# The first four score units from unstacked 64-row parts, products with zeros on TensorE, and an earlier load of the second batch

## The edit

The scores of units 0 to 3 of block 0 are made by direct_scores, for both heads of a query tile at once, from the unstacked parts: three products (high by high, low by high, high by low) with 64 rows each, where the stacked form has two products with 128 rows. For block 0 the halves of Q get buffers of their own (xl2r and w1r, which are used later for the MLP), so that they wait for no copy. Every half has its own semaphore. TensorE runs products of a tensor of zeros before the first transposes (12), after the first direct scores (8) and after the second (8). The rotary tables are loaded in two pieces, K's first, and the second sequence of x is loaded before the copies to the stacked tensors instead of after them.

```diff
@@ -66,6 +66,7 @@
 WB_GROUP = 2
 WB_GROUPS = PAIRS // WB_GROUP
 ROUTES = 8
+DIRECT = 4
 PV_TILES = BLOCKS * TILES
 PV_BUFS = 4
 BLOCK_FILLS = 2 * UNITS + TILES
@@ -122,6 +123,7 @@
         xl2 = sb("xl2", [P, HALF])
         xl2r = sb("xl2r", [P, 2, HALF], F32R)
         w1r = sb("w1r", [P, 2, HID], F32R)
+        zeros = kst[1][0][:, 0:HALF]
         hb = [sb(f"hb{i}", [P, HALF]) for i in range(2)]
         th = [sb(f"th{i}", [P, HALF]) for i in range(2)]
         act2 = sb("act2", [P, CHUNKS, HALF])
@@ -166,14 +168,14 @@
 
 
         x_loaded = [sem(f"x_loaded{b}") for b in range(BATCH)]
-        x_first, ident_loaded, tab_loaded = sem("x_first"), sem("ident_loaded"), sem("tab_loaded")
+        x_first, ident_loaded, tab_loaded = sem("x_first"), sem("ident_loaded"), [sem(f"tab_loaded{i}") for i in range(2)]
         aw_loaded, wo_loaded, cw_loaded, moe_loaded = (sem(n) for n in (
             "aw_loaded", "wo_loaded", "cw_loaded", "moe_loaded"))
-        consts_set = sem("consts_set")
+        consts_set, zeros_set = sem("consts_set"), sem("zeros_set")
 
         st1_done, var1_done, rstd1_done, xn1_done = sem("st1_done"), sem("var1_done"), sem("rstd1_done"), sem("xn1_done")
         proj_filled, proj_drained, hi_done, lo_done = sem("proj_filled"), sem("proj_drained"), sem("hi_done"), sem("lo_done")
-        stacked = [sem(f"stacked{i}") for i in range(2)]
+        stacked = [sem(f"stacked{i}") for i in range(QK)]
 
         scores_ready, max_done, exp_done = sem("scores_ready"), sem("max_done"), sem("exp_done")
         pv_filled, pv_drained, wo_drained = sem("pv_filled"), sem("pv_drained"), sem("wo_drained")
@@ -204,9 +206,23 @@
             if not (isinstance(value, int) and value <= 0):
                 eng.wait_ge(s, value)
 
-        def stacked_by(n, i):
-
-            return 16 * 2 * HEADS * (2 * n + i // 2)
+        def parts_of(n, i):
+
+            return (parts[0], parts[1], xl2r, w1r)[i] if n == 0 else parts[i % 2]
+
+        def stacked_by(n):
+
+            return 16 * 2 * HEADS * n
+
+        def parts_free(eng, n, i):
+
+            if i >= 2 and n > 0:
+                eng.wait_ge(stacked[i - 2], stacked_by(n + 1))
+            elif n == 1:
+                eng.wait_ge(stacked[i], stacked_by(1))
+                eng.wait_ge(stacked[2], stacked_by(1))
+            elif n > 1:
+                eng.wait_ge(stacked[i + 2], stacked_by(n))
 
         def xcols(n, tile, tiles):
 
@@ -238,7 +254,9 @@
             sp.dma_start(x[:, HT * D:TILES * D], x_v[0, :, HT * D:TILES * D]).then_inc(x_loaded[0], 16)
             sp.dma_start(ident[:], ident_in).then_inc(ident_loaded, 16)
             sp.dma_start(aw[:], a_w[0]).then_inc(aw_loaded, 16)
-            sp.dma_start(tab[:], tables).then_inc(tab_loaded, 16)
+            for kind in (1, 0):
+                sp.dma_start(tab[:, kind], tables[:, kind]).then_inc(tab_loaded[kind], 16)
+            sp.dma_start(x[:, TILES * D:2 * TILES * D], x_v[1]).then_inc(x_loaded[1], 16)
 
             def stack(n, par, i):
 
@@ -247,12 +265,12 @@
                 after(sp, scores_ready, UNITS * (n - 1))
                 for h in range(HEADS):
                     for low in range(2):
-                        src, to = parts[i % 2][h * DH:(h + 1) * DH], slice(low * DH, (low + 1) * DH)
+                        src, to = parts_of(n, i)[h * DH:(h + 1) * DH], slice(low * DH, (low + 1) * DH)
                         if i < 2:
                             src, dst = src[:, low, :], kst[par][h][to, cols]
                         else:
                             dst = qst[par][h][to, :, cols]
-                        sp.dma_start(dst.bitcast(F32), src.bitcast(F32)).then_inc(stacked[i % 2], 16)
+                        sp.dma_start(dst.bitcast(F32), src.bitcast(F32)).then_inc(stacked[i], 16)
 
             def spread_weights(g):
 
@@ -279,7 +297,7 @@
             for i in range(QK):
                 stack(0, 0, i)
 
-            for b in range(1, BATCH):
+            for b in range(2, BATCH):
                 sp.dma_start(x[:, b * TILES * D:(b + 1) * TILES * D], x_v[b]).then_inc(x_loaded[b], 16)
             sp.dma_start(wo[:], wo_w[0]).then_inc(wo_loaded, 16)
             sp.dma_start(cw[:], c_w[0]).then_inc(cw_loaded, 16)
@@ -323,14 +341,34 @@
 
         @block.tensor
         def _(pe):
+            def warm_up(count):
+
+                for _ in range(count):
+                    nc.tensor.matmul(mcb[:], zeros[:, 0:P], zeros[:], start=True, stop=True)
+
+            def direct_scores(t):
+
+                if t == 0:
+                    pe.wait_ge(lo_done, 3)
+                else:
+                    pe.wait_ge(exp_done, 2 * t)
+                for kh in range(2):
+                    for ql, kl in ((0, 0), (1, 0), (0, 1)):
+                        for h in range(HEADS):
+                            rows = slice(h * DH, (h + 1) * DH)
+                            last = nc.tensor.matmul(sc[h][:, kh * HALF:(kh + 1) * HALF], xl2r[rows, ql, t * P:(t + 1) * P],
+                                                    parts[kh][rows, kl, :], start=(ql, kl) == (0, 0), stop=kl == 1)
+                            if kh == 1 and kl == 1:
+                                last.then_inc(scores_ready, 1)
+
             def scores(n, par, u):
 
                 h, qt, unit = u % HEADS, u // HEADS, UNITS * n + u
-                if u == 0:
-                    pe.wait_ge(stacked[0], stacked_by(n + 1, 0))
-                    pe.wait_ge(stacked[1], stacked_by(n, 2))
+                if u == (DIRECT if n == 0 else 0):
+                    for i in range(3):
+                        pe.wait_ge(stacked[i], stacked_by(n + 1))
                 if u == UNITS // 2:
-                    pe.wait_ge(stacked[1], stacked_by(n + 1, 0))
+                    pe.wait_ge(stacked[3], stacked_by(n + 1))
 
                 for low in range(2):
                     for kh in range(2):
@@ -454,7 +492,11 @@
                 for u in range(UNITS):
                     transpose_probs(n, u, 0)
                     transpose_probs(n, u, 1)
-                    if u + 2 < UNITS:
+                    if n == 0 and u + 2 < DIRECT:
+                        if u % 2 == 1:
+                            direct_scores(u // 2 + 1)
+                            warm_up(8)
+                    elif u + 2 < UNITS:
                         scores(n, par, u + 2)
                     elif has_a:
                         scores(n + 1, 1 - par, u + 2 - UNITS)
@@ -473,11 +515,14 @@
                     for item in items[len(early):]:
                         stage_c(n - 1, *item)
 
+            pe.wait_ge(zeros_set, 1)
+            warm_up(12)
             pe.wait_ge(ident_loaded, 16)
             for i in range(A_FILLS):
                 stage_a(0, i)
-            for u in range(2):
-                scores(0, 0, u)
+            direct_scores(0)
+            pe.wait_ge(proj_drained, 6)
+            warm_up(8)
             for n in range(BLOCKS):
                 iteration(n, n % 2, n + 1 < BLOCKS, n > 0)
 
@@ -586,8 +631,10 @@
             def round_hi(n, i):
 
                 act.wait_ge(proj_drained, A_FILLS * n + 3 + i)
-                after(act, stacked[i % 2], stacked_by(n, i))
-                nc.scalar.copy(parts[i % 2][:, 0, :], qkf[i % 2][:]).then_inc(hi_done, 1)
+                parts_free(act, n, i)
+                if n == 1:
+                    act.wait_ge(scores_ready, DIRECT)
+                nc.scalar.copy(parts_of(n, i)[:, 0, :], qkf[i % 2][:]).then_inc(hi_done, 1)
 
             def norm2(n, half):
                 act.wait_ge(mlp_filled, C_FILLS * n + C_IDX["tx", half, 0] + 1)
@@ -766,8 +813,9 @@
 
             def qk_low(n, i):
                 dve.wait_ge(hi_done, QK * n + i + 1)
-                after(dve, stacked[i % 2], stacked_by(n, i))
-                nc.vector.tensor_tensor(parts[i % 2][:, 1, :], qkf[i % 2][:], parts[i % 2][:, 0, :].bitcast(F32), ALU.subtract).then_inc(lo_done, 1)
+                parts_free(dve, n, i)
+                to = parts_of(n, i)
+                nc.vector.tensor_tensor(to[:, 1, :], qkf[i % 2][:], to[:, 0, :].bitcast(F32), ALU.subtract).then_inc(lo_done, 1)
 
             def v_out(n, par, half):
                 dve.wait_ge(proj_filled, A_FILLS * n + 2 + QK + half + 1)
@@ -1081,6 +1129,7 @@
                     if not has_a:
                         prepare_first(u)
                     if not has_c and u in (9, 10):
+                        dve.wait_ge(stacked[3], stacked_by(1))
                         split_w1(0, u == 10)
                     if has_c and u == UNITS - 1:
                         gelu(n - 1, 1, CHUNKS - 1)
@@ -1097,6 +1146,7 @@
                     if has_c and u == UNITS - 1:
                         mlp_out(n - 1, 1)
 
+            nc.vector.memset(zeros[:].bitcast(F32), 0.0).then_inc(zeros_set, 1)
             nc.vector.memset(epsneg[:], -0.5).then_inc(consts_set, 1)
             for half in range(2):
                 dve.wait_ge((x_first, x_loaded[0])[half], 16)
```

(6 more changed lines are left out.)

## What the kernel has to compute

```python
xl = _ln(x, ln1_g, ln1_b)
q = (xl @ wq + bq).reshape(b_, s_, NH, DPH)      # NH = 2 heads of DPH = 64
k = (xl @ wk + bk).reshape(b_, s_, NH, DPH)
v = (xl @ wv + bv).reshape(b_, s_, NH, DPH)
qk = _apply_rotary(jnp.concatenate([q, k], axis=-2), sinu)
q, k = jnp.split(qk, 2, axis=-2)
q = q / math.sqrt(DPH)
probs = jax.nn.softmax(jnp.einsum('bqhd,bkhd->bhqk', q, k), axis=-1)
att = jnp.einsum('bhqk,bkhd->bqhd', probs, v).reshape(b_, s_, h_)
```

## Baseline

| what | before |
|---|---|
| time, median of 3 runs | 781.73 us (780.0 to 783.12) |
| profiled execution, time | 782.19 us |
| its span in the profile | 780.4 us |
| busy share of the span: TensorE matmul, weight load | 94%, 75% |
| busy share: VectorE, ScalarE, GpSimd | 67%, 64%, 9% |
| chain that ended last: TensorE, ScalarE, VectorE, DMA | 82%, 6%, 5%, 1% |
| one maximum over 128 x 1024 (L737), one exponential (L571), mean | 1219 ns, 1129 ns |
| one load of a stacked Q part (256 KB), of a K part (128 KB), issue to landing, median | 4.7 us, 2.4 us |

### Its profile

How to read it: one execution, slowest core, us unless ns; L and a number is a source line. 1 busy time by engine, 2 the same in 40 slices (tenths; PEclk the granted TensorE clock), 3 DMA queues, 4 the chain that set the end, 5 groups by cost and what they waited for, 6 DMA issues and landing times.

```text
span 780.4 us, 14979 instructions
## 1 busy us (share of the span) xinstructions
PE 737.0 (94%) x5600; PEld 583.3 (75%) x5600; DVE 524.9 (67%) x1295; ACT 503.2 (64%) x966; POOL 71.9 (9%) x134
## 2 busy tenths in 40 slices
PE   5499999999999999999999999989999999999995
PEld 3377778887887788788778878868776776666663
DVE  4357576676658676664966666587559869877775
ACT  2377676869778785977787597669735554444432
POOL 1010110100001010000001000011001111010001
PEclk9699999999999999999999999999999999999998
DMA  4904202400510240052024004400052353444550
GB/s 124 278 8 113 51 1 55 109 1 2 141 37 2 55 108 5 2 123 68 2 55 108 1 3 105 138 16 14 1 110 53 72 137 82 103 97 116 123 123 28
DMA packets 29208, 54.09 MB, mean 69 GB/s; under 512 B 4176, under 2 KB 4816, under 8 KB 29008
## 3 DMA queue, kind: packets, MB, share of 16 engines
q1 hardware_dynamic: 29136, 53.13, 27.9%
HBM read 25.59 MB, written 2.36 MB: 36 GB/s over the span
## 4 chain that ended last, share of the span: by engine, by line
PE 82%; ACT 6%; DVE 5%; issue 3%; DMA 1%; POOL 1%; SPq 0%; DVEq 0%; POOLq 0%; ACTq 0%
PE sc L337 13%; PE sc L489 11%; PE mcb L420 8%; PE ob L349 7%; PE tb L360 7%; PE ob L513 7%; PE tb L349 7%; PE ob L360 6%; PE mcb L414 5%; PE mab L381 3%; ACT prob L571 3%; PE mcb L402 2%; PE mab L385 1%; PE mcb L407 1%; ACT pt L563 1%
## 5 line engine op out<-in xcount | busy, mean ns | idle before, releaser
L737 DVE TENSOR_REDUCE nmax<-sc 128x1 f32<-128x1024 f32 x128 | 156.0, 1219 | 127.9 <-PE sc L337 127.5
L337 PE MATMUL sc<-kst,qst 128*128 128x512 f32 x512 | 153.0, 422 | 9.4 <-DMA qst<-parts 9.4
L571 ACT ACTIVATE prob<-sc,nmax 128x1024 f32<-128x1024 f32 x128 | 144.5, 1129 | 18.7 <-DVE nmax L737 18.7
L563 ACT COPY pt<-ob 128x512 f32<-128x512 f32 x128 | 76.1, 594 | 63.4 <-PE ob L349 62.7
L489 PE MATMUL sc<-kst,qst 128*128 128x512 f32 x256 | 104.6, 490 | 0.0
L337 PEld LDWEIGHTS sc<-kst,qst 128*128 128x128 f32 x512 | 88.6, 193 | 21.3 <-DMA qst<-parts 9.6
L349 PE MATMUL ob<-ident,prob 128*128 128x128 f32 x512 | 79.9, 279 | 8.5 <-ACT att L577 4.7
L563 ACT COPY pt<-tb 128x512 f32<-128x512 f32 x128 | 75.8, 592 | 15.9 <-PE tb L349 15.9
L349 PE MATMUL tb<-ident,prob 128*128 128x128 f32 x512 | 81.1, 281 | 4.5 <-ACT pt L563 2.4
L489 PEld LDWEIGHTS sc<-kst,qst 128*128 128x128 f32 x256 | 48.0, 188 | 35.2 <-issue 29.5
L349 PEld LDWEIGHTS ob<-ident,prob 128*128 128x128 f32 x512 | 57.4, 142 | 21.6 <-ACT prob L571 8.0
(11 more groups left out here) (121 smaller groups left out, 1067.8 us busy)
## 6 DMA issues: line engine op xcount, KB each, us to landing
qst<-parts SPq DMA_DIRECT2D x64, 256.0 KB, 4.7
kst<-parts SPq DMA_DIRECT2D x64, 128.0 KB, 2.4
wb<-wrow SPq DMA_DIRECT2D x32, 256.0 KB, 4.8
prob<-wrow SPq DMA_DIRECT2D x32, 256.0 KB, 6.6
xn<-x_in SPq DMA_DIRECT2D x8, 256.0 KB, 6.1
out<-pt SPq DMA_DIRECT2D x8, 256.0 KB, 6.8
x<-x_in SPq DMA_DIRECT2D x3, 512.0 KB, 5.6
cw<-c_w SPq DMA_DIRECT2D x2, 515.0 KB, 4.9
```

The source lines that it names most:

```text
L337: last = nc.tensor.matmul(sc[h][:, kh * HALF:(kh + 1) * HALF], qst[par][h][:, low, qt * P:(qt + 1) * P], kst[par][h][:, kh * HALF:(kh + 1) ...
L563: nc.scalar.copy(ptile(n, u // HEADS)[:, h, 4 * fill:4 * fill + 4, :], pvbank(k)[:].rearrange("p (k c) -> p k c", c=P)).then_inc(pv_draine ...
L571: nc.scalar.activation(prob[h][:], sc[h][:], ACT.Exp, bias=nmax[:, u % 4:u % 4 + 1], accum_out=rowsum[:, par, u:u + 1]).then_inc(exp_done, 1)
L737: nc.vector.tensor_reduce(nmax[:, u % 4:u % 4 + 1], sc[h][:], AX.X, ALU.max, negate=True).then_inc(max_done, 1)
```

## Measured

The kernel now needs 1.0% less time.

| what | before | after |
|---|---|---|
| time, median | 781.82 us (7 runs, 780.0 to 783.18) | 773.63 us (7 runs, 771.95 to 777.13) |
| ratio of the times, 95% interval | | 0.9898 [0.9884, 0.9912] |
| profiled execution: time, span | 782.19, 780.4 us | 774.02, 772.2 us |
| TensorE: busy, share of the span | 737.0 us, 94% | 740.7 us, 96% |
| start of the first scores | 28.44 us | 18.59 us |

The account below looks back on a forecast made before the run. TensorE's waiting in the first 40 us was taken as the bound: 8.8 us from the wait for stacking and 2.5 to 3 us from faster projections, together 9 to 12, taken as 10.7, giving 771 us (767 to 775.5).

Parts of the forecast that it names:

- A shift at the start reaches the end: Behind block 0's start TensorE is nearly always busy (94% of the span), so an earlier start ends the kernel similarly earlier.
- The term of the wait: Block 0's start: no wait for stacking; direct scores after about 19 us, unit 2's transposes about 30.6 us, 8.8 us sooner.
- The step that failed: the first zero products: Before the projections: if 12 zero products bring the clock up, the chain up to Q is 2.5 to 3 us shorter.
- The later zero products: Behind the direct scores: zero products fill gaps, at up to 2 us of TensorE if they run slowly.
- The earlier load of x: At the start: a risk that it delays the copies, one part of the slower case of about 787 us.

## Afterwards

### Why the prediction was right about the gain and its cause, and wrong about the zero products

The main cause is that the first scores are made from the unstacked parts (the direct scores) and no longer wait for the copies to the stacked tensors. TensorE had stood 9.41 us in front of them, and its scores now start at 18.59 instead of 28.44 us. With the direct scores undone alone (and the later zero products that stand behind them), the kernel took 780.97 us, 0.999 of the time before, although the separate buffers, the earlier load and the first zero products were all there. The change as a whole takes 773.63 us, against 781.82 us before. The clock is a smaller cause: with stacked scores and 44 zero products that keep it up through the wait, the kernel took 779.07 us, still 5.4 us more than the changed one, of which up to 0.8 us is the delay that the 44 products themselves cause, an estimate from the trace.

**A shift at the start reaches the end.** The forecast said that behind block 0's start TensorE is almost always busy, so that what is won there is kept. It held: the distance between the two executions is 8.65 us at the maxima of unit 4, 8.60 us at 485 us and 8.2 us at the end. The missing 0.45 us is lost at one later wait, at about 515 us, behind which the clock was lower in the execution after the change. The execution without the first zero products met a faster clock there (0.66 us for the four transposes, as before the change), and its distance stayed: 8.16 us in block 0, 8.14 us at the last unit.

**The term of the wait.** Forecast: direct scores at about 19 us, unit 2's transposes at about 30.6 us, 8.8 us sooner. Measured: 18.59 us, 30.76 us, and 8.64 us sooner, but with the help of the first zero products, which have a term of their own. Without these the values are 19.07 us and 31.23 us, so the wait is worth 8.2 us (39.40 less 31.23), with the later zero products that keep the clock up behind it. The forecast took 1.4 to 2.8 us for 12 products with 64 rows, and they took 1.67 us: from start to the next instruction 1.60 us, or 0.133 us each, against 0.23 us for a score product with 128 rows and the same 512 columns (four of them take 0.92 us of the chain of work that ended last). The two heads' products lie in different halves of the rows, and by this time they overlap. The Trainium skill (page "TensorEngine Tiling (Array Packing)", section "Theoretical Speedup") states up to 2 times for a contraction of at most 64; 0.23 over 0.133 is 1.7 times here. The other side of doing both heads at once: from the first scores to unit 2's transposes it now takes 12.2 us and took 11.0 us before, even at the lower clock, since the second pair of scores starts only when both heads' exponentials have read the first pair. That this order costs the time was read from the timeline and not tried by itself.

**The step that failed: the first zero products.** The forecast gave them 2.5 to 3 us, for projections at full instead of half speed, and took about 1.9 us of that into its 10.7 us (10.7 less 8.8). In the profiled execution they brought 0.48 us: they raised the clock (0.63 us for the first four transposes, against 1.08 us without them), but over two groups of short transposes, with gaps of 0.76, 0.62 and 0.87 us, it fell again, and the first two pairs of projections took 1.96 and 1.91 us. The outcome is not the same in every execution. Of the five traced ones with the same 12 products, four have a first pair of 1.96 or 2.07 us. Only the one with the x load put back ran the projections at full speed throughout (1.12 us for the first pair), and its first scores start at 16.75 us, 2.3 us sooner than without the 12 products (19.07 us). Over all runs, taking them out cost 1.6 us by the medians and 2.4 us by the ratios. So the term exists, but the forecast took it as certain, and the clock kept its level up to the projections in one execution of five. With more zero products up to the projections, the trace has the term, 1.91 us, and 772.31 us were measured; but the interval overlaps that of the changed kernel, so a gain by them is not shown. The Trainium skill (page "TensorE: Matmul & The Clock Gate", section "Part 1: The HAM clock gate") says that the clock has only two levels and that the moment of its rise varies between runs with the phase in which the kernel meets it; the different outcomes of the same 12 products agree.

**The later zero products.** The forecast had them as fillers of gaps and a possible cost of up to 2 us of TensorE, and gave them no term. They are worth 3.1 us by the medians: without them the clock was 0.50 between 25 and 30 us, transposes took 1.12 instead of 0.66 us, and the kernel 776.74 us, outside the forecast range. That the range held rests on them. The 2.11 us that eight of them take lie in the time of the first maxima and exponentials and delay nothing. The clock is not the cause of the whole gain, though: with stacked scores and TensorE kept busy through the wait by 44 zero products, the kernel still took 779.07 us.

**The earlier load of x.** The forecast saw it only as a risk for the copies. It is a condition of the gain: with that one load put back behind the copies the kernel took 781.53 us, ratio 1.0 to before. VectorE then waits 11.27 us for it ahead of unit 2's maxima, which start at 32.20 instead of 28.24 us. Before the change they started at 36.88 us only, behind scores that had waited for the copies, and VectorE shows no wait for this load.

Total: forecast 771 us (767 to 775.5), measured 773.63 us. Of the forecast gain of 10.7 us, 8.2 us came. In the two profiled executions (782.19 and 774.02 us) the other 2.5 us are 1.4 us of the first zero products (about 1.9 us taken, 0.48 us in the trace), 0.6 us of the term of the wait (8.8 us taken, 8.2 us in the trace), and 0.45 us lost at the wait at 515 us. The first and the last of these depend on the clock that an execution happens to meet, so in another execution they come out otherwise.

### What to carry to other kernels

Where the start of a chain is bounded by a rearrangement of data, a costlier form of the first few products on data as they lie can be cheaper than the wait, if everything that the program order puts behind that wait comes earlier as well: here one load left in its old place took back the whole gain. The clock of TensorE is worth a term of its own at every wait, and products with zeros ahead of it are no guarantee: in four of five executions the clock was low again when the real work came, where short bursts with gaps lay between. Read from the durations of the first real products at which clock they ran, in more than one execution.

### What the runs showed of the hardware that was not expected

The granted clock that the profile gives for a stretch can be wrong near the start. Without the first zero products the stretch from 10 to 15 us reads 1.00, while two projections in it take 1.91 us, against 1.02 us at full speed. The same holds for the kernel before, in the same stretch. That stretch of the kernel without the first zero products (busy time of TensorE, its weight load, VectorE, ScalarE and GpSimd with their counts, then the granted clock, DMA share and GB/s):

```profile
10.00:15.00 5.00, 4.20 (x5) 1.85 (x6) 1.06 (x2) 1.37 (x2) 0.00 (x0) 1.00 0.03 13
```

And a stretch without any gap of 1 us was enough for the clock to fall: after more than 5 us of zero products without a pause (1.44 to 6.93 us) came two groups of transposes of some 0.6 us with gaps of 0.76, 0.62 and 0.87 us, and the projections behind them were slow. Whether the gaps or the transposes between them let it fall was not tried, and in the execution with the x load put back it did not fall. The spread of the times fits this: 5.2 us over seven runs of the changed kernel (771.95 to 777.13), and 1.2 us over four runs (771.46 to 772.68) with the gaps filled; that the one follows from the other was not shown, as only one execution of each kernel was traced.
